# Counting edges below node-tile thresholds: part of the thresholds moved from VectorE to ScalarE

## The diff under test

VectorE keeps the compares for thresholds 1 to 45. ScalarE does thresholds 46 to 97: for each it applies Sign to (j - 0.5) minus the tile number over all 1664 edges of a row and sums the result, which is the number below minus the number not below. VectorE prepares the 0.5 offsets in `halves`, and turns ScalarE's 52 sums into counts at the end with one instruction. Each Sign waits for the one before it. The count of the destinations stays whole on VectorE.

```diff
+ACT_FROM = 46
...
+        b.signs = sb("signs", [E_ROWS, E_COLS], BF16)
+        b.halves = sb("halves", [P, P])
...
         @block.vector
         def _(dve):
             dve.wait_ge(own_loaded, 32)
-            count_below(nc, b, Chain(dve, count_steps), b.own_i, b.own_tile, b.source_count)
-
-
-def count_below(nc, b, done, ends, node_tile, count):
+            done = Chain(dve, count_steps)
+            done(nc.vector.tensor_scalar(out=b.halves[:], in0=g.iota[:], scalar1=-0.5, scalar2=None, op0=ALU.add))
+            count_below(nc, b, done, b.own_i, b.own_tile, b.source_count, ACT_FROM, tiles_ready)
+            dve.wait_ge(signs_summed, NT - ACT_FROM)
+            done(nc.vector.tensor_scalar(out=b.source_count[:, ACT_FROM:NT], in0=b.source_count[:, ACT_FROM:NT],
+                                         scalar1=0.5, scalar2=float(E_COLS // 2), op0=ALU.mult, op1=ALU.add))
+
+        @block.scalar
+        def _(act):
+            act.wait_ge(tiles_ready, 1)
+            for j in range(ACT_FROM, NT):
+                nc.scalar.activation(b.signs[:], b.own_tile[:], ACT.Sign, bias=b.halves[:, j:j + 1], scale=-1.0,
+                                     accum_out=b.source_count[:, j:j + 1]).then_inc(signs_summed, 1)
+                act.wait_ge(signs_summed, j - ACT_FROM + 1)
+
+
+def count_below(nc, b, done, ends, node_tile, count, end=NT, tiles_ready=None):
...
     done(nc.vector.tensor_copy(node_tile[:], b.node_tile_i[:]))
+    if tiles_ready is not None:
+        done.eng.sem_inc(tiles_ready, 1)
...
-    for j in range(1, NT):
+    for j in range(1, end):
         done(nc.vector.tensor_scalar(out=b.below[:], in0=node_tile[:], scalar1=float(j), scalar2=None,
                                      op0=ALU.is_lt, op1=ALU.add, accum_out=count[:, j:j + 1]))
```

More of the change, by code:

```diff
@@ L235, in load_ends @@
 def load_ends(nc, g, b, src, dst):
-    with phase(nc, "tails_set", "own_loaded", "far_loaded", "count_steps") as (
-            block, tails_set, own_loaded, far_loaded, count_steps):
+    with phase(nc, "tails_set", "own_loaded", "far_loaded", "count_steps", "tiles_ready", "half_steps",
+               "signs_summed") as (
+            block, tails_set, own_loaded, far_loaded, count_steps, tiles_ready, half_steps, signs_summed):
         @block.gpsimd
```

## What the kernel has to compute

```python
h = jnp.maximum(_layernorm(x, axis=-1), 0.0)
x = x + _L0_gnn_ref(h, edge_index, ...)   # three attention layers
h = jnp.maximum(_layernorm(x, axis=-1), 0.0)
x = x + _L1_gnn_ref(h, ..., src, dst)     # query-key attention
h = jnp.maximum(_layernorm(x, axis=-1), 0.0)
x = x + _L2_gnn_ref(h, ..., src, dst)     # two layers of plain sums
h = jnp.maximum(_layernorm(x, axis=-1), 0.0)
x = x + _L3_gnn_ref(h, edge_index, ...)   # mean over neighbours
...
# in each of them, for some message m:
out = jax.ops.segment_sum(m[src], dst, num_segments=12500)
```

## Where the time went without the edit

| what | value |
|---|---|
| time, median of 3 runs | 18806.57 us |
| time of the profiled execution | 18811.89 us |
| span of the profiled execution | 18810.1 us |
| VectorE (DVE) busy | 10825.3 us, 58% of the span |
| GpSimd (POOL) busy | 10268.7 us, 55% |
| TensorE (PE) busy | 8585.6 us, 46% |
| ScalarE (ACT) busy | 1796.8 us, 10% |
| last count of the sources ends | 237.45 us after the start |
| granted TensorE clock, 48 to 1300 us | 1.00 |
| granted TensorE clock, 2960 to 5000 us | 0.51 |

### One profiled run, no edit

The page is one execution under the profiler, slowest core; times in us unless marked ns, Lnnn a source line. Parts: engine busy times, 40 slices in busy tenths (PEclk is TensorE's granted clock), DMA queues, the critical chain, the costliest instruction groups (busy, mean ns, idle before and its releaser), DMA issues. The chain is left out here.

```text
span 18810.1 us, 245102 instructions
## 1 busy us (share of the span) xinstructions
PE 8585.6 (46%) x55493; PEld 7174.5 (38%) x55494; DVE 10825.3 (58%) x22624; ACT 1796.8 (10%) x4271; POOL 10268.7 (55%) x10513
## 2 busy tenths in 40 slices
PE   0016203454444444444444465654445544554455
PEld 0005202444433444434444355554225422542255
DVE  8896014555555555545555666666446644664466
ACT  0000000000000000000000111111330133013300
POOL 0777744777737777567777277775007400740064
PEclk9999985555555555555555666666557755775576
DMA  0000013444433444333444333333778577856787
GB/s 7 1 1 2 2 33 84 104 103 105 103 66 104 105 104 105 74 96 104 103 104 102 71 100 99 100 99 74 210 216 259 148 212 215 260 146 189 216 254 184
DMA packets 1641161, 2192.40 MB, mean 117 GB/s; under 512 B 402376, under 2 KB 1130626, under 8 KB 1640584
## 3 DMA queue, kind: packets, MB, share of 16 engines
q0 software_dynamic: 446720, 1015.63, 23.1%
q1 hardware_dynamic: 970140, 765.62, 12.4%
q10 hardware_dynamic: 223920, 407.73, 7.9%
HBM read 1442.46 MB, written 475.96 MB: 102 GB/s over the span
## 5 line engine op out<-in xcount | busy, mean ns | idle before, releaser
L1386 POOL DMA_INDIRECT arena<-gat_table,idx_stage x5280 | 5208.8, 987 | 2380.3 <-issue 1647.7
L2072 POOL DMA_INDIRECT arena<-edge_rows,idx_stage x1728 | 1638.6, 948 | 3993.5 <-ACT idx_stage L2060 3507.6
L1314 PE MATMUL ps_sum<-arena 128*128 128x100 f32 x14080 | 3086.8, 409 | 499.2 <-DVE arena L1694 416.3
L1314 PEld LDWEIGHTS ps_sum<-arena 128*128 128x128 f32 x14080 | 2924.4, 316 | 567.7 <-issue 567.7
L1309 DVE TENSOR_TENSOR acc<-acc,ps_sum 128x100 f32 x7040 | 1808.5, 257 | 1452.0 <-issue 467.8
L1992 PE MATMUL ps_rows<-arena 128*128 x5280 | 1384.9, 443 | 1756.7 <-issue 1411.7
L1270 POOL DMA_INDIRECT arena<-kv_table,idx_stage x1760 | 1759.0, 999 | 767.0 <-issue 563.7
L605 POOL DMA_INDIRECT edge_pairs<-pair_stage,place_stage x1664 | 1600.6, 962 | 719.2 <-issue 506.5
L1501 PE MATMUL ps_dst<-arena 128*128 x5280 | 757.1, 189 | 2620.4 <-DVE arena L1300 2397.6
L2092 PE MATMUL ps_sum<-arena 128*128 128x96 bf16 (+1 forms) x20736 | 1341.5, 243 | 970.1 <-DVE acc L2125 910.8
L1501 PEld LDWEIGHTS ps_dst<-arena 128*128 128x128 bf16 x5280 | 549.8, 104 | 2937.7 <-issue 2786.5
(11 more groups left out here) (288 smaller groups left out, 9407.5 us busy)
## 6 DMA issues: line engine op xcount, KB each, us to landing
edge_rows<-acc SPq DMA_DIRECT2D x660, 640.0 KB, 3.5
dloc_rows<-dloc_row_dram ACTq DMA_DIRECT2D x1555, 256.0 KB
arena<-arena SPq DMA_DIRECT2D x660, 400.0 KB
arena<-gat_table,idx_stage POOLq DMA_INDIRECT x5280
arena<-kv_table,idx_stage POOLq DMA_INDIRECT x1760
arena<-edge_rows,idx_stage POOLq DMA_INDIRECT x1728, 4.1
edge_pairs<-pair_stage,place_stage POOLq DMA_INDIRECT x1664, 2.1
gat_table<-arena SPq DMA_DIRECT2D x42, 350.0 KB
```

The source lines that it names most:

```text
L1314: last = nc.tensor.matmul(ps_sum[:, k // 4, (k % 4) * P:(k % 4) * P + width], onehot[:, r, k, :], rows[:, r, k, 0:width], start=True, stop ...
L1386: nc.gpsimd.indirect_dma_start(out=g.gat_ring[:, r, k, :], out_offset=None, in_=g.gat_table[:, :], in_offset=bass.IndirectOffsetOnAxis(ap= ...
L2072: nc.gpsimd.indirect_dma_start(out=bf16_ring[:, r, k].rearrange("p s w -> p (s w)"), out_offset=None, in_=g.edge_rows[:, :], in_offset=bas ...
```

## Timing with the edit

New time over old: 0.9953, so close to no change.

The changed kernel takes 18723.12 us (median of 6 runs, 18713.20 to 18726.51) against 18809.15 us for the kernel before, timed beside it: 86.0 us less, ratio 0.9953 with a 95% interval of 0.9940 to 0.9966. That is inside the range of the forecast, 11 us above its 18712. The span of the profiled execution is 18711.5 us.

A forecast was written before the change was run, and what follows sets the result against it. VectorE alone was taken to bound the count phase. ScalarE's 91 us, a 1.28 us table load and some 0.3 us correction end it 94 us earlier: 18806.6 - 94 = 18712 us, range 18694 to 18740 us.

The forecast's parts named there:

- VectorE's share, 45 x 1.93 us, ending at about 137.5 us: Count phase: VectorE's own 45 counts take 86.9 us, with about 0.3 us for the offsets, through at about 137.5 us.
- ScalarE as the longer share, 52 x 1.75 us: Count phase: ScalarE's 52 Signs at a pitch of 1.75 us take 91 us and end the phase.
- the line through two other activations: Price of a Sign, estimated from activations of 512 and 4704 columns: 0.833 ns a column, 1590 ns for 1664 columns.
- The read of the sum, put at what it costs VectorE, 0.08 us: Count phase, per Sign: reading the accumulator adds 0.08 us, VectorE's price, within the 1.75 us pitch.
- One table load of 1.28 us ahead of the Signs: Count phase: one ScalarE table load adds 1.28 us to the phase.
- A second load when the function changes back to a copy, hidden: After the count phase: a possible second table load falls into ScalarE's wait for the first sorted block, costing nothing.
- Sum of the phase, 94 us: Count phase: it ends near 143.5 instead of 237.5 us, 94 us earlier, all of it on the path.
- The scatter and all behind it move forward as they stand: After the count phase: sort, scatter and the rest start earlier with unchanged lengths, so the whole 94 us arrives.

## Looking back

### Why the prediction was right, and where a step failed

The main cause of the gain is the count phase: 97 compares in a row on VectorE became 45 there and 52 Signs beside them on ScalarE, and the phase that waits for all of them begins at 146.1 instead of 238.4 us, 92.3 us earlier. With the 97 compares put back on VectorE, and ScalarE's Signs left running, the kernel took 18817.3 us against 18820.3 before: no gain. With all 97 on ScalarE alone the phase gained only 11.6 us. So the gain lies in two engines working side by side, neither in ScalarE's step, which at 1.81 us is little shorter than VectorE's 1.93, nor in anything else that the change brought.

- **VectorE's share, 45 x 1.93 us, ending at about 137.5 us:** it ended at 138.0. Right; the two engines did not slow each other.
- **ScalarE as the longer share, 52 x 1.75 us:** right in kind, and somewhat small. The step is 1.81 us, so the term is 93.9 us and not 91. The Sign took 1682 ns where the line through two other activations gave 1590; the sum is not the reason, since a Sign without it took 1681 ns too. The read of the sum, put at what it costs VectorE, 0.08 us, added 0.1 us to the step: without the sum the step was 1.71 us. The page "ScalarE: Activation LUTs" of the Trainium skill (section "What ACT_TABLE_LOAD costs") gives 280 ns + 0.833 ns a column for an activation whose bias is a column of a tile, about 93 ns more than without one. By that, 1664 columns take 1666 ns, an estimate; the trace agrees within 16 ns. No run here took the bias away.
- **One table load of 1.28 us ahead of the Signs:** wrong in place. The load ran at 12.9 us, in the wait for the edge lists, and cost nothing.
- **A second load when the function changes back to a copy, hidden:** there was none. The page "ScalarE: Activation LUTs" of the Trainium skill (section "Table sets: the hidden batching unit") says that cheap functions such as copy are in every set; the trace agrees, with one load in the first 800 us, of 1283 ns.
- **Sum of the phase, 94 us:** measured 92.3. The two small misses, 2.9 us more for the Signs and 1.28 us less for the table load, cancel in part.
- **The scatter and all behind it move forward as they stand:** right for the scatter, whose first transfer came 92.3 us earlier and its last 93.7. As a rule for the rest of the program this step failed. A change of the count also changes the length of VectorE's program, and so the place of the attention layers' loops in it. With 26 counts on ScalarE the phase gained 49.9 us and the kernel only 21; with 48 small memsets of an unread tile added ahead of VectorE's first wait, which put its loops back where they were, it gained 54. And the kernel before, with 80 such memsets and no other change, got 33 us slower.

In the changed kernel itself this costs little. Its first two layers fetch 124 and 123 blocks of instructions against 105 and 104 before, the third 105 as before, but in the profiled executions the three layers take 7264.3 us against 7266.4. With VectorE's loops put back by 100 memsets the gain was 93.6 us instead of 86.0. The two gains were timed on different occasions, each beside the kernel before, and their intervals overlap (ratios 0.9951 and 0.9953, each with about 0.0014 to either side), so whether the missing 6 us of the 92.3 went there or are scatter stays open. The forecast of 18712 us took no account of it; that it came within 11 us is in part luck, as the loops landed in a mild place. With the 29 us that were lost with 26 counts on ScalarE, the same sum gives 18741 us, at the upper end of the range.

### What to carry to other kernels

When one engine does a row of equal, independent steps that everything waits for, and another engine sleeps through them, share the row so that both end together. (With the steps measured here that would be 50 counts on ScalarE and not 52, an estimate that ends the phase some 3 us earlier.) Read the slower engine's step from the nearest rows with the same kind of operands (here the bias column), and look where its table load falls. An edit that adds or removes instructions ahead of a long loop can cost as much as a small edit gains, 33 us here for 80 instructions: compare the fetches of the instruction queue and the "issue" waits (idle time without a visible releaser) per pass before explaining a small difference by anything else. If they differ, a few harmless instructions placed in an idle wait show what the shift alone costs.

### What the runs showed of the hardware

The time of an unchanged loop can depend on how many instructions stand ahead of it: with 80 more of them on VectorE, small memsets done in an idle wait, the kernel before took 33 us longer (ratio 1.0018, 1.0009 to 1.0027). The instruction queue moves blocks of 8192 bytes; in the attention layers it fetched 104 or 105 of them a layer with VectorE's program at its old length or 3 instructions longer, 123 to 125 when it was 48 or 190 instructions shorter or 80 longer, and 124, 123 and 105 when it was 100 shorter. Places 80 forward and 48 back, 128 apart, gave the same fetches and the same stalls (VectorE idle without a visible releaser, 79 and 20 times in the first layer). The page "Vector Engine (DVE) Microarchitecture Reference" of the Trainium skill (section "Instruction fetch and dispatch (NX sequencer)") gives an instruction 64 bytes; by that a block holds 128 of them, and the two places 128 instructions apart, with the same fetches and stalls, agree.

Worse and better places differ: with all counts on ScalarE (190 instructions fewer on VectorE) the three layers took 16 us longer than in the trace before; with 26 counts there (48 fewer) they took 22 us longer, and with 80 memsets in the kernel before 24 us, though VectorE's stalls grew in these two by 64 to 65 us in one layer. The rest replaces waits that were there already: in the first layer VectorE's wait for the gathered rows fell from 566.9 us to 507.5 with 26 counts on ScalarE and to 507.0 with the 80 memsets.

The stalls carry the label "issue", which only says that no releaser is visible. The 20 that came, one in a pass of the loop, where VectorE adds up the attention scores are waits for instructions as far as the trace shows: a block was being fetched in 19 of them. Those where it adds the summed messages are not shown to be: no block was being fetched in any of the 79, and their number does not go with the fetches one for one, as in the second layer of the changed kernel with 100 memsets, where VectorE stalled 67 times there with 104 fetches. Nor is a wait with this label always added idle time. With all compares on VectorE and the Signs left running, ScalarE had 20 of them in the first layer, 210.0 us, against 2 and 18.2 us in the kernel before, but its waits for VectorE at the same line fell from 1541.0 to 1351.9 us, and the kernel's time was that of before.
